# A transformer block on one core: new schedule tables, and TensorE takes two attention slots together

### What is the reference?

```python
h = take(projection, x)                                   # one row of 256 for each token
# attention on layernorm(h)
qkv = x @ W_qkv + b_qkv
q_row_2 = max(sum(abs(q), -1), -1) ** 2                   # one number for each batch and head
k_col_2 = max(sum(abs(k), -2), -1) ** 2
denom   = sqrt(sum(q * q, (-2, -1))) * max(sum(abs(x), -2), -1)
sim     = -(q_row_2 - 2 * (q @ k.T) + k_col_2) / denom
h = h + (softmax(sim) @ v) @ W_proj + b_proj
# feed-forward on layernorm(h): ternary weights, activations rounded to 8 bits for each token
h = h + bitlinear(gelu(bitlinear(x, W1, b1)), W2, b2)
```

### What was edited?

A table is now a list of rows sorted by slot, and the slot may be a fraction, which gives the order within a slot across all tables. The slots of most pieces move (the tables for the middle rounds are shown; those for the first and last round move likewise). On TensorE an even slot and the odd one after it are a pair if either carries a piece for TensorE: the order is then scores, the pieces of both slots, scores, values of the slot before the pair, values of the pair's first slot. A pair without such a piece keeps the old order. probs has a third buffer, and the waits on it follow. grow moves into the last quarter of work, with one wait for it, and the second diag block becomes a piece of its own.

```diff
 def plan(*tables):
-    items, first, n = [], {}, 0
-    for s in range(SLOTS):
-        here = [it for table in tables for it in table[s]]
...
+    rows = sorted((row for t in tables for row in t), key=lambda row: row[0])
+    items, first, n = [[] for _ in range(SLOTS)], {}, 0
+    for s, name, arg in rows:
...
+        items[int(s)].append(it)
...
-H_ITEMS = table(("load", 0, 36), ("base", 0, 40))
+H_ITEMS = table(("load", 0, 52), ("base", 0, 57))
...
 R_ITEMS = preparation(xT=(0, 0, 1, 1), q=((2, 3), (4, 5), (6, 7), (16, 17)),
-                      k=((18, 19), (22, 23), 27, 27), v=(46, 46, (47, 48), (49, 50)),
-                      xsum=2, sq=(6, 18), sk=(24, 28), absq=20, diag=28, qrow=(29, 30), stat=(37, 41),
-                      fold=42, split=(44, 45, 52, 55), stage=52)
+                      k=((18, 19), 27, 27, 27), v=(48, 48, 48, (49, 50)),
+                      xsum=2, sq=(6, 17.5), sk=(27.1, 27.2), absq=18, diag=27.3, qrow=(22, 24), stat=(29, 30),
+                      fold=31, split=(34, 36.5, 51, 54), stage=50)
 F_ITEMS = feed_forwards(proj=(8, 9, 10, 11, 12, 13, 14, 15), rstd=16,
-                        xq=(17, 18, 20, 21, 26, 32, 36, 40), xqT=(19, 20, 21, 24, 31, 34, 38, 42),
-                        up=(20, 21, 24, 25, 33, 36, 40, 44),
-                        gelu=((range(0, 4), 26), (range(4, 8), 45)),
-                        gq=(28, 31, 34, 38, 47, 50, 53, 56), gT=(31, 34, 38, 42, 51, 54, 57, 60),
-                        down=(32, 35, 39, 43, 52, 55, 58, 61), store=62)
+                        xq=(17, 18, 20.5, 22, 26, 31.5, 39.5, 44.5),
+                        xqT=(17.9, 19.9, 20.9, 22.9, 35.9, 39.9, 43.9, 45.9),
+                        up=(20, 21, 23, 25, 36, 40, 44, 46),
+                        gelu=((range(0, 4), 26), (range(4, 8), 47)),
+                        gq=(29, 33, 36.6, 40.5, 50, 52, 54.5, 57), gT=(31, 34, 38, 42, 52, 55, 58, 61),
+                        down=(32, 35, 39, 43, 53, 56, 59, 62), store=63)
...
-        probs = sb("probs", [P, 2, GH, HALF])
+        probs = sb("probs", [P, 3, GH, HALF])
...
             def slot(b, s, carried):
...
-                if s > 0:
-                    values(b, s - 1)
-                elif b > 0:
-                    values(b - 1, SLOTS - 1)
-                carried()
+                def values_before(n):
+                    if n >= 0:
+                        values(n // SLOTS, n % SLOTS)
...
+                now = b * SLOTS + s
+                paired = any(it[0] in UNITS_OF or it[0] in FIRST_HALF
+                             for t in (s - s % 2, s - s % 2 + 1) for it in ROUNDS[b][0][t])
+                scores()
+                if not paired:
+                    values_before(now - 1)
+                    carried()
+                elif s % 2 == 0:
+                    carried(s)
+                    carried(s + 1)
+                else:
+                    values_before(now - 2)
+                    values_before(now - 1)
...
-                    if p == 0 and b * SLOTS + s >= 2:
-                        act.wait_ge(pv_done, b * SLOTS + s - 1)
-                    nc.scalar.activation(probs[:, s % 2, 2 * p:2 * p + 2, :], s_ps[:, n % 2, :, :],
+                    if p == 0 and b * SLOTS + s >= 3:
+                        act.wait_ge(pv_done, b * SLOTS + s - 2)
+                    nc.scalar.activation(probs[:, (b * SLOTS + s) % 3, 2 * p:2 * p + 2, :], s_ps[:, n % 2, :, :],
```

More of the change, by code:

```diff
@@ L43, in table @@
 def table(*rows):
[L45 to L48, removed]
+    return sorted(((s, name, arg) for name, arg, s in rows), key=lambda row: row[0])
 def halves(name, slots):
@@ L66, in preparation @@
                  *halves("k", k), ("absq", 0, absq),
-                 *[("sk", i, sk[i]) for i in range(DT)], ("diag", 0, diag),
+                 *[("sk", i, sk[i]) for i in range(DT)], ("diag", 0, diag), ("diag", 1, diag),
                  ("qrow", 0, qrow[0]), ("qrow", 1, qrow[1]), ("stat", 0, stat[0]), ("stat", 1, stat[1]),
@@ L74, in feed_forwards @@
 def feed_forwards(proj, rstd, xq, xqT, up, gelu, gq, gT, down, store):
-    rows = [("rstd", 0, rstd)]
+    rows = [("rstd", 0, rstd), ("store", 0, store)] + [("gelu", tiles, s) for tiles, s in gelu]
     for t in range(NT):
@@ L79, in feed_forwards @@
                  ("xqT", t, xqT[t]), ("xq", t, xq[t]), ("proj", t, proj[t])]
[L80 to L83, removed]
+    return table(*rows)
 SPLITS = [("k", 0), ("q", 0), ("k", 1), ("q", 1)]
-H_ITEMS = table(("load", 0, 36), ("base", 0, 40))
-W_ITEMS = table(("wload", 0, 2), ("wabs", 0, 44), ("wsum", 0, 45), ("wsum", 1, 45),
-                ("tern", 0, 51), ("tern", 1, 53), ("wT", 0, 54), ("wT", 1, 55), ("wT", 2, 58), ("wT", 3, 59))
+H_ITEMS = table(("load", 0, 52), ("base", 0, 57))
+W_ITEMS = table(("wload", 0, 2), ("wabs", 0, 42), ("wsum", 0, 44), ("wsum", 1, 44.1),
+                ("tern", 0, 46.5), ("tern", 1, 53.5), ("wT", 0, 50), ("wT", 1, 54), ("wT", 2, 58), ("wT", 3, 60))
 W_NAMES = ("wload", "wabs", "wsum", "tern", "wT")
@@ L111 @@
 FIRST_ITEMS = table(("stats", 0, 1), ("norm", 0, 2))
[L112 to L121, removed]
+R_FIRST = preparation(xT=(5, 5, 7, 7), q=((9, 11), (13, 15), (17, 19), (21, 23)),
+                      k=((25, 26), (28, 29), (31, 32), (34, 35)),
+                      v=((41, 43), (45, 46), (48, 49), (51, 52)),
+                      xsum=8, sq=(16, 24), sk=(30, 36), absq=24, diag=36.5, qrow=(27, 30), stat=(38, 39),
+                      fold=40, split=(42, 43, 50, 53), stage=51)
+F_LAST = feed_forwards(proj=(8, 9, 11, 12, 14, 15, 17, 18), rstd=19,
+                       xq=(20, 21, 23.5, 25.5, 30.5, 36, 40, 44), xqT=(21.9, 22.9, 24.9, 26.9, 36.9, 40.9, 44.9, 48.9),
+                       up=(23, 25, 27, 29, 37, 41, 45, 49), gelu=((range(0, 4), 30), (range(4, 8), 50)),
+                       gq=(32, 35, 38.5, 42.5, 52, 53.5, 55.5, 57), gT=(34, 38, 42, 46, 53, 55, 58, 60),
+                       down=(35, 39, 43, 47, 54, 56, 59, 61), store=62)
 PRE_ITEMS = table(("stats", 0, 0), ("norm", 0, 0), *[("xT", u, 0) for u in range(4)], ("gather", 0, 0),
@@ L126 @@
                   ("sk", 1, 1), ("v", 0, 1), ("absq", 0, 1), ("diag", 0, 1), ("v", 1, 1), ("qrow", 0, 2), ("qrow", 1, 2),
+                  ("diag", 1, 2),
                   ("stat", 0, 2), ("stat", 1, 2), ("fold", 0, 2), ("v", 2, 2), ("v", 3, 2),
@@ L145, in plan @@
 def plan(*tables):
-    items, first, n = [], {}, 0
-    for s in range(SLOTS):
-        here = [it for table in tables for it in table[s]]
[L150 to L157, removed]
+    rows = sorted((row for t in tables for row in t), key=lambda row: row[0])
+    items, first, n = [[] for _ in range(SLOTS)], {}, 0
+    for s, name, arg in rows:
+        it = name, arg
+        if name in FIRST_HALF:
+            first[it] = n
+        if name in UNITS_OF:
+            assert first.get((name + "a", arg), n) == n
+            first[it] = n
+            n += UNITS_OF[name]
+        items[int(s)].append(it)
     return items, first, n
@@ L243, in block_kernel @@
         absq = work[:, N:3 * N].rearrange("p (i n) -> p i n", i=DT)
+        grow = work[:, 3 * N:4 * N]
         stat = sb("stat", [P, 8])
@@ L249, in block_kernel @@
         gcol = sb("gcol", [P, 1])
-        grow = sb("grow", [P, N])
         gtmp = sb("gtmp", [P, H])
@@ L360, in run, with carried @@
                 for s in range(SLOTS):
-                    def carried():
+                    def carried(s=s):
                         for it in items[s]:
@@ L512, in values @@
                                             vs[og // HALVES % 2][:, j, hh, :],
-                                            probs[:, s % 2, hh, :],
+                                            probs[:, (b * SLOTS + s) % 3, hh, :],
                                             start=(j == 0), stop=(j == NT - 1))
@@ L554, in slot, with scores @@
                     pe.wait_ge(staged[g % 2], (b * 2 + g // 2 + 1) * STAGED)
[L555 to L564, removed]
-                if s > 0:
-                    values(b, s - 1)
-                elif b > 0:
-                    values(b - 1, SLOTS - 1)
-                carried()
+                def scores():
+                    for p in range(PAIRS):
+                        n = (b * SLOTS + s) * PAIRS + p
+                        if n >= 2:
+                            pe.wait_ge(exp_done, n - 1)
+                        for a in range(2):
+                            r = slice(KROWS * a, KROWS * (a + 1))
+                            last = nc.tensor.matmul(s_ps[:, n % 2, a, :], kh[g % 2][r, p, j * P:(j + 1) * P],
+                                                    qh[g % 2][r, p, half * HALF:(half + 1) * HALF],
+                                                    start=True, stop=True)
+                        last.then_inc(s_full, 1)
+                def values_before(n):
[14 more added lines that the diff above has]
+                    values_before(now - 1)
```

(8 more changed lines are left out.)

### What did one profiled run look like?

How to read it: one execution, slowest core, us unless ns; L and a number is a source line. 1 busy time by engine, 2 the same in 40 slices (tenths; PEclk the granted TensorE clock), 3 DMA queues, 4 the chain that set the end, 5 groups by cost and what they waited for, 6 DMA issues and landing times.

```text
span 925.7 us, 11807 instructions
## 1 busy us (share of the span) xinstructions
PE 722.7 (78%) x4308; PEld 265.3 (29%) x4308; DVE 485.7 (52%) x1091; ACT 571.5 (62%) x602; POOL 167.4 (18%) x156
## 2 busy tenths in 40 slices
PE   0750699999799989859999889589999777984464
PEld 0320222233233323223333223133242222323122
DVE  5684024355425767765343769637036374413895
ACT  0000578777687777656877687378878858780222
POOL 4320031052021200700011103500102034001110
PEclk9995699999899999979999999799999798997666
DMA  4106946085735341822870705336646045111001
GB/s 131 45 11 154 223 116 102 14 128 193 134 67 99 55 60 21 140 87 52 191 132 5 111 1 94 73 104 118 170 65 110 5 75 86 26 46 24 1 0 46
DMA packets 31874, 76.78 MB, mean 83 GB/s; under 512 B 12608, under 2 KB 14272, under 8 KB 31296
## 3 DMA queue, kind: packets, MB, share of 16 engines
q1 hardware_dynamic: 27648, 66.50, 36.2%
q0 software_dynamic: 3072, 8.39, 3.8%
q10 hardware_dynamic: 1088, 1.05, 0.4%
HBM read 49.69 MB, written 21.76 MB: 77 GB/s over the span
## 4 chain that ended last, share of the span: by engine, by line
PE 46%; DVE 17%; ACT 14%; issue 5%; DMA 5%; POOL 4%; SPq 2%; DVEq 0%; ACTq 0%; POOLq 0%
PE o_ps L511 17%; PE s_ps L561 13%; ACT probs L616 11%; PE m_ps L436 4%; PE m_ps L467 3%; PE m_ps L497 2%; DVE hid L1116 2%; ACT hid L602 2%; POOL h L774 2%; DVE sg L1074 2%; PE m_ps L445 2%; PE m_ps L482 1%; DMA parts_dram<-work 1%; DMA qh<-parts_dram 1%; DVE hid L1078 1%
## 5 line engine op out<-in xcount | busy, mean ns | idle before, releaser
L616 ACT ACTIVATE probs<-s_ps 128x1024 f32<-128x1024 f32 x512 | 492.4, 1026 | 231.0 <-PE s_ps L561 230.9
L511 PE MATMUL o_ps<-probs,vs 128*32 128x512 f32 x2048 | 280.8, 621 | 0.6 <-ACT probs L616 0.6
L561 PE MATMUL s_ps<-qh,kh 64*128 64x512 f32 x1024 | 212.8, 474 | 80.9 <-ACT probs L616 42.4
L561 PEld LDWEIGHTS s_ps<-qh,kh 64*128 64x128 f32 x1024 | 85.5, 190 | 242.6 <-ACT probs L616 186.0
L436 PE MATMUL m_ps<-xT,wqkv 128*128 128x512 f32 x128 | 66.7, 628 | 1.3 <-DVE xT L949 0.8
L511 PEld LDWEIGHTS o_ps<-probs,vs 128*32 128x32 f32 x2048 | 40.8, 109 | 86.9 <-issue 85.4
L960 DVE TENSOR_SCALAR qk<-m_ps,bqk 128x512 f32<-128x512 f32 x32 | 23.8, 749 | 75.0 <-PE m_ps L436 75.0
L822 POOL TENSOR_TENSOR h<-h,b_row 128x256 f32<-128x256 f32 x32 | 25.5, 796 | 193.0 <-DVE xq L1079 193.0
L497 PE MATMUL m_ps<-w2T,gqT 128*128 128x256 bf16 x256 | 37.8, 296 | 26.9 <-DVE gqT L1126 22.9
L602 ACT ACTIVATE hid<-hid 128x1024 f32<-128x1024 f32 x32 | 31.8, 1047 | 42.5 <-DVE hid L1116 42.5
L1116 DVE SCALAR_TENSOR_TENSOR hid<-m_ps,sx,b_row 128x512 f32<-128x512 f32 x64 | 45.2, 745 | 21.4 <-PE m_ps L482 21.3
(11 more groups left out here) (116 smaller groups left out, 667.7 us busy)
## 6 DMA issues: line engine op xcount, KB each, us to landing
parts_dram<-work SPq DMA_DIRECT2D x32, 512.0 KB
qh<-parts_dram SPq DMA_DIRECT2D x96, 128.0 KB
kh<-parts_dram SPq DMA_DIRECT2D x32, 256.0 KB
kh<-parts_dram SPq DMA_DIRECT2D x32, 128.0 KB
attn<-o_sb SPq DMA_DIRECT2D x64, 64.0 KB
a_div<-inv_dram SPq DMA_DIRECT2D x64, 64.0 KB, 2.3
out_h<-h SPq DMA_DIRECT2D x4, 1024.0 KB, 6.9
kh<-parts_dram SPq DMA_DIRECT2D x32, 112.0 KB
```

Source lines behind the costliest of these rows:

```text
L511: last = nc.tensor.matmul(o_ps[32 * hh:32 * hh + 32, og % 2, :], vs[og // HALVES % 2][:, j, hh, :], probs[:, s % 2, hh, :], start=(j == 0) ...
L561: last = nc.tensor.matmul(s_ps[:, n % 2, a, :], kh[g % 2][r, p, j * P:(j + 1) * P], qh[g % 2][r, p, half * HALF:(half + 1) * HALF], start= ...
L616: nc.scalar.activation(probs[:, s % 2, 2 * p:2 * p + 2, :], s_ps[:, n % 2, :, :], ACT.Exp).then_inc(exp_done, 1)
```

### How fast was the old version?

| what | value |
| --- | --- |
| median of 3 runs (lowest to highest) | 931.6 us (928.88 to 931.71) |
| profiled execution, its time / its span | 927.41 us / 925.7 us |
| TensorE products busy | 722.7 us (78%) |
| ScalarE busy | 571.5 us (62%), of it 492.4 in the 512 exponentials |
| VectorE busy | 485.7 us (52%) |
| first to last score product, start times | 98.4 to 828.5 us |
| chain that ended last, largest lines | values 17%, scores 13%, exponentials 11% |

### What did the forecast say?

The prediction took TensorE to bound the kernel over most of the four attention rounds. It summed 931.6 - 17 (fewer switches) + 28 (copy on ScalarE) to about 943 us, between 910 and 966.

### Faster or slower?

Run time went up by 7.9%.

The changed kernel takes 1005.43 us (median of 4 runs, 1001.29 to 1006.3) against 931.65 us before: a ratio of 1.079, 95% interval 1.0754 to 1.0826. It is slower by 73.8 us. The profiled execution's span grows from 925.7 to 1004.5 us. TensorE is busy for 742.6 us instead of 722.7, and idle for 261.9 instead of 203.0: of the 78.8 us by which the span grew, 59 are idle time of TensorE and 20 are the same products running longer. (The trace after lacks the records of 19 of the 4308 products, so a few us of that idle time are in fact work.)

The account below looks back on a forecast made before the run.

Parts of the forecast that it names:

- The gain from fewer switches between kinds of product: TensorE, slot pairs: two switches fewer save about 0.35 us where both slots carry a full piece; about 50 pairs, 17 us.
- The copy on ScalarE: o_ps copy at every eighth slot waits for later values: about 1.5 us, some 28 times, 42 us; a third taken off.
- VectorE's waits against the tables: Pairs holding gT and its own down uncover VectorE's copy; tables spread other VectorE work better; set against each other.
- The rival, that the new tables end most VectorE stalls: Two full rounds: new tables end most VectorE stalls, some 15 us each; time near 915 us; chance of faster 0.32.

### Why was the prediction right in direction and wrong in size?

The prediction was 943 us, slower, within 910 to 966; measured were 1005.4 us, 73.8 us slower than before. The main cause is the new order on TensorE, in two parts of similar size, and a smaller one is the tables. Taken one after the other on the new tables, the steps add up: the new tables with the old order cost 14.7 us (931.1 to 945.8); taking together two slots whose pieces wait for VectorE costs 29.1 us (969.7 with such pairs, 940.65 without, both with the copy of o_ps moved behind the exponentials of the pair's second slot); leaving that copy at its old, early place costs 35.7 us (1005.4 against 969.7); and the pairs of independent pieces gain 5.1 us (945.8 to 940.65). That is 74.4 us. The sizes depend on the tables: on those of before, the new order cost 36.7 us in all.

**The gain from fewer switches between kinds of product: right for one pair, too large in sum.** The prediction had 0.35 us for a pair with two full pieces, about 50 such pairs and 17 us in all. Such a pair went from 5.44 to 5.11 us, 0.33 less. But on the new tables, with the copy moved and only pairs of independent pieces taken together, the kernel gained 5.1 us: of those 47 pairs 17 gained 0.33 or 0.34 us, and most pairs with a piece in only one slot gained about 0.2 us or lost about 0.4. On the tables of before the same took the kernel from 929.4 to 914.05 us, 15.4 us gained, but only 9.6 of it in the pairs themselves (24 of 49 at 0.33 or 0.34 us).

**The copy on ScalarE: right mechanism, somewhat small.** The prediction saw that the copy at every eighth slot waits for values now placed behind both pieces and the second scores, put 1.5 us on each, 42 us in all, and took a third off for stretches where VectorE is behind. The trace has 1.54 us for one copy. The assumed 28 us were 35.7 in the changed kernel, shown by moving the copy alone. With the new order on the tables of before the same move gave 18.8 us: the waits for exponentials fell by 29.4 us there, and those for gqT and xqT rose by 10.5. How much such a term costs depends on what else is late.

**VectorE's waits against the tables: the step that failed.** The prediction noted that a gT and its own down would stand in one run, so that VectorE's copy between them is no longer covered, said that the tables spread other VectorE work better, and set the two against each other at zero. Both turned out to be costs, so nothing offset: 29.1 us from the pairs and 14.7 us from the tables, 44 us of the 62 by which the forecast was short. (The rest lies in the copy, 7.7 us more than assumed, and in the gain, 12 us less.) Two things were not counted. First, it is not only gT and down: any piece of the odd slot moves ahead of a score block and two value blocks, so its input from VectorE is due earlier than its slot says; TensorE stood idle for 4.38 us in front of the transpose of xq at slot 17, and the products behind it ran at half the clock. Second, the new tables set most of the first transposes into the slot of their own xq. With the new tables and the old order, TensorE's waits for xq were 32.3 us instead of 6.8, while those for gqT fell only from 22.9 to 10.1.

**The rival, that the new tables end most VectorE stalls, some 15 us in each full round: true only in part.** The longest such wait, 10.8 us for gqT at slot 43, is gone on the new tables: slots 42 and 43 of the second round go from 16.67 to 6.12 us. But slots 16 to 23 of that round go from 23.66 to 35.65 us, 9.1 us of which TensorE waits for xq, and with the old order on the new tables the kernel took 945.8 us, not 915.

What was not isolated over the whole execution: the time that the lower clock behind such waits costs by itself. In one pair it was 2.30 of 3.75 us. TensorE's busy time grew by 19.9 us with the same products, and that is contained in the parts above.

### What carries over to other kernels?

Grouping work to save switches pays only for pieces whose inputs are long ready: here pairs with two full independent pieces gained 0.33 us each, while two pairs with a piece fed by another engine shortly before lost 3.4 and 3.8 us, since the work that used to cover the round trip had moved behind it. When a product is delayed on one engine, look up every reader of its result on the others, and move those reads by as much: one copy left at its old place cost 35.7 us. A table that looks spread out by slot has to be read in the order in which the engine takes the pieces.

### What did the runs show of the hardware?

A wait of TensorE can be paid for beyond its length. Behind 4.38 us of idleness in the changed kernel the granted clock stood at 0.50 from 323 to 329 us, the score block took 1.22 us instead of 0.73 and the value products 3.64 instead of 1.92. Where the same pair waited 2.93 us and kept the full clock, in the third round of the changed kernel with the copy moved, it took 8.30 us instead of 12.05. The wait alone does not tell: with the copy at its early place TensorE waited 2.94 us there, and the score block behind it took 1.22 us again. Switches between the three product shapes of this kernel cost about 0.16 us each at the full clock (5.44 against 5.11 us for two slots with two fewer).
